# Probabilities times values as two matmuls of 64 queries per head

## The chip, the cores and the metric

The kernel runs on all 8 cores of one Trainium2 chip, as eight independent programs on different data. The metric is the device time of the slowest core, in microseconds (us). Of the cores' engines, TensorE (PE) multiplies matrices; its loads of weights are listed apart (PEld). VectorE (DVE), ScalarE (ACT) and GpSimd (POOL) do the rest, and SyncE (SP) issues the DMAs.

## The reference

The reference is a stack of eight small layers on an activation of 2 x 512 tokens x 128 features. The change touches one of them, a transformer of four layers with 16 query heads, 4 key and value heads, causal attention and a mixture of 8 experts:

```python
scores = jnp.einsum('bhqd,bhkd->bhqk', q, k) / jnp.sqrt(jnp.asarray(HD, x.dtype))
scores = scores + causal_bias
attn = jax.nn.softmax(scores, axis=-1)
out = jnp.einsum('bhqk,bhkd->bhqd', attn, v)     # HD = 64
out = out.transpose(0, 2, 1, 3).reshape(b, s, NH * HD)
```

All of it is float32. The line that computes `out` is the one that is written otherwise.

## The kernel before, in words

Each core holds one batch (512 tokens, four tiles of 128) and computes the first three transformer layers for all of its tokens; the last layer it computes for its own 128 tokens alone.

A sweep is one query tile of one group of four query heads that share a key head. Its work is cut into blocks, one for each key tile of 128 keys that the causal mask leaves: 136 blocks in all (40 for each of the first three layers, 16 in the last). One block goes through these steps:

- `score_block` (L1340 to L1347) makes the transposed scores of 128 keys against 4 heads x 128 queries in one bank of PSUM: a matmul of 512 columns, a mask where one is due (L1342, L1344), and a second matmul (L1347) that takes off each row's maximum. It waits for POOL's shift (L997).
- ScalarE takes the exponential into `probs_block` (L1691): 128 keys x 512 float32, 128 queries for each of the 4 heads.
- `block_values` (L1350 to L1371) multiplies. For each of the 4 heads the weights are that head's slice of `probs_block` (128 keys x 128 queries), and the moving operand is `v_ones` of this key tile: 64 value columns and one of ones, 65 in all. The result, 128 queries x 65, accumulates over the blocks of the sweep in bank 5 or 6 of PSUM. Every float32 matmul shows in the trace as two loads of weights and two matmuls (here called two passes), so a block has 8 loads and 8 matmuls at L1369. The last one signals `block_used`.

After the last block of a sweep VectorE divides by the sum that the column of ones gave (`sum_rec`, L2189, and `attn_out`, L2193), TensorE transposes the result (`turn_out`, L1377), and ScalarE copies it out (L1697).

The other steps on TensorE in these stages are the row scores for the maxima (`rows`, L1312 to L1322, read by VectorE at L2182), the projections of the next group or layer (L1034 to L1036, with the rotary embedding on VectorE and GpSimd behind them), the output projection (L1387) and, between the attention stages, the experts (L1034 to L1036 and L1427).

The order of all steps is written out ahead: `transformer_steps` gives each step a place in a list of slots, the list is sorted once, and every engine walks it and issues its share of each step. So TensorE's order is fixed, and each step waits by semaphores for what it reads. A wait that belongs to the first instruction of a step stands on its load of weights.

One earlier stage already uses 64 columns of weights. `values2` (L1208 to L1214) makes two matmuls one after the other, one for each of two heads, the first into PSUM partitions 0 to 63 and the second into 64 to 127, with 77 rows, 64 columns of weights and 256 moving columns of float32. In the trace's shapes this is 77\*64, where the first number is the rows and the second the columns of the weights.

Of the kernel before, what the change touches and what calls it, by code (L numbers as in the profile page):

```python
# [46 lines left out]
HPG = NH // NG  # L47
VC = HD + 1
ROT = 4
SBUFS, PBUFS = 2, 4  # L50
# [51 lines left out]
def first_of_pair(g):  # L102
    return g - g % 2
# [336 lines left out]
def number(part, *key):  # L440
    return NUMBER[part, key]
# [41 lines left out]
def experts_before(i, n):  # L483

    l, _, qt = SWEEPS[i]
    if l == LAST:
        return (LAST - 1, 1) if i in layer_sweeps(l)[:n] else None
    return (l, 0) if i in layer_sweeps(l)[NG * TPH:NG * TPH + n] else None


def transformer_program(nc, a, out):
    with ExitStack() as ctx:
        def sb(name, shape, dt=F32):
            return ctx.enter_context(nc.sbuf_tensor(name, shape, dt))
# [6 lines left out]
        bank = [psum[:, i, :] for i in range(8)]  # L501
# [58 lines left out]
        first = ExitStack()  # L560
# [117 lines left out]
        v_ones = sb("v_ones", [P, NG, NT, VC])  # L678
# [6 lines left out]
        probs_block = sb("probs_block", [P, PBUFS, 512])  # L685
# [83 lines left out]
        def tok(n):  # L769
            return slice(n * P, (n + 1) * P)  # L770
# [244 lines left out]
        def _(pe):  # L1015
# [334 lines left out]
            def block_values(b):  # L1350

                i, kb = BLOCKS[b]
                l, g, _ = SWEEPS[i]
                first, last = b == FIRST_BLOCK[i], b + 1 == FIRST_BLOCK[i + 1]
                pe.wait_ge(block_exp, b + 1)
                pe.wait_ge(v_ready, number("values_out", l, first_of_pair(g), kb // TPH))
                if first and i < 2:

                    pe.wait_ge(ctx_exp, number("context_probs", 4, 1, CPAIRS - 1))
                    pe.wait_ge(ctx_normed, number("context_normal", 4, 1))  # L1360
                    pe.wait_ge(masks_ready, 1)
                if first and i >= 2:
                    pe.wait_ge(oT2_ready, number("out", i - 2))
                if first and experts_before(i, 2):

                    pe.wait_ge(weighed, number("weigh", *experts_before(i, 2), NE - 1))
                for h in range(HPG):

                    mm = pe.matmul(bank[5 + i % 2][:, h * VC:(h + 1) * VC], probs_block[:, b % PBUFS, tok(h)], v_ones[:, g, kb, :],  # L1369
                                   start=first and h == 0, stop=last and h == HPG - 1)  # L1370
                mm.then_inc(block_used, 1)  # L1371

            def turn_out(i):
# [87 lines left out]
            for part, key in STEPS:  # L1461
# [48 lines left out]
                elif part == "gate3":  # L1510
                    first_product3("gate3", key[0], 0, gate3_full)
                elif part == "up3":
                    first_product3("up3", key[0], 1, up3_full)
                elif part == "turn3":
                    turn3(*key)
                elif part == "keys_values4":
                    keys_values4(*key)
                elif part == "query4":
                    query4(*key)
                elif part == "features":  # L1520
                    features(*key)
                elif part == "project":
                    project(*key)
                elif part == "rows":
                    rows(*key)
                elif part == "block":
                    score_block(*key)
                elif part == "values":
                    block_values(*key)
                elif part == "turn":  # L1530
                    turn_out(*key)
                elif part == "wo":
                    output_projection(*key)
                elif part == "route":
                    route(*key)
                elif part == "up":
                    expert_up(*key)
                elif part == "down":
                    expert_down(*key)
# [974 lines left out]
```

## Time and profile before

| | us |
|---|---|
| median of 3 runs | 833.7 |
| lowest and highest | 833.39, 834.9 |
| the profiled execution, its own time | 834.16 |
| its span on the slowest core (core 5) | 832.4 |
| spans of the 8 cores | 824.5 to 832.4 |

The profile is of one execution on the slowest core. The span is the time from its first to its last instruction; what lies around it is 1.8 us. In the rows further down, a duration of a TensorE instruction is from its start to its modelled end, and starts follow each other far faster than that, so what a matmul costs is read from the distance between starts: of a merged row with its count, (length of the row - length of one) / (count - 1).

### The profile page before, as it was taken

The page shows a single profiled execution, that of the slowest core. Times are in us where ns is not written, and L with a number is a line of the kernel's source. Part 1 is how long each engine was busy: PE and PEld are TensorE (multiplying, and loading weights), DVE is VectorE, ACT ScalarE, POOL GpSimd, SP SyncE. Part 2 cuts the span into 40 slices and gives each one's busy share as a digit, 9 for nine tenths or more (in the row PEclk, how much of TensorE's full clock was granted, in tenths as well). Part 3 has the DMA queues.
Part 4 walks back from the last instruction along what each step waited for, and adds up shares of the span by engine and source line. Part 5 has one row for each costly group of instructions (what it writes and reads, how often), then busy time and mean ns, then how long its engine had stood idle before and what let it go on. Part 6 is the DMA issues. An engine that isn't in the chain of part 4 may idle for free.

```text
span 832.4 us, 13608 instructions; the slowest of 8 cores (824.5 to 832.4 us)
## 1 busy us (share of the span) xinstructions
PE 687.4 (83%) x4675; PEld 615.8 (74%) x4675; DVE 526.4 (63%) x1445; ACT 351.3 (42%) x743; POOL 273.3 (33%) x388
## 2 busy tenths in 40 slices
PE   4978597266769789899999889999979989589858
PEld 2867475145758778798999779899978879367747
DVE  4453856773686596766578885675987645662453
ACT  2312354121445465555455564444555523353221
POOL 6222632111464055455202653450145320441000
PEclk9967599557789899799999897999999999689869
DMA  7200000002050000000041000001300003500004
GB/s 213 66 1 1 0 2 0 1 0 83 1 174 4 1 23 13 12 1 2 27 133 32 23 12 1 1 26 58 97 22 12 13 26 96 208 1 1 2 0 156
DMA packets 13277, 32.15 MB, mean 39 GB/s; under 512 B 2917, under 2 KB 6143, under 8 KB 13082
## 3 DMA queue, kind: packets, MB, share of 16 engines
q1 hardware_dynamic: 13210, 31.28, 11.9%
q8 instruction: 39, 0.64, 0.3%
q14 instruction: 28, 0.23, 0.1%
HBM read 31.21 MB, written 0.07 MB: 38 GB/s over the span
## 4 chain that ended last, share of the span: by engine, by line
PE 60%; DVE 18%; issue 9%; POOL 6%; ACT 5%; DMA 1%; SPq 0%; POOLq 0%; DVEq 0%; ACTq 0%
PE psum L1369 10%; PE psum L1034 4%; PE psum L1427 4%; PE psum L1035 3%; PE psum L1036 3%; PE psum L1387 3%; PE psum L1312 3%; PE psum L1347 3%; PE psum L1340 3%; DVE q_parts L2170 2%; DVE negmax L2182 2%; PE psum L1453 2%; PE psum L1111 2%; POOL rot_cos L985 2%; POOL rot_sin L984 2%
## 5 line engine op out<-in xcount | busy, mean ns | idle before, releaser
L1369 PEld LDWEIGHTS psum<-v_ones,probs_block 128*128 128x128 f32 x1088 | 148.8, 201 | 11.7 <-issue 0.8
L1369 PE MATMUL psum<-v_ones,probs_block 128*128 128x65 f32 x1088 | 143.0, 278 | 0.0
L1691 ACT ACTIVATE probs_block<-psum 128x512 f32<-128x512 f32 x136 | 81.1, 599 | 108.1 <-PE psum L1347 106.7
L2182 DVE TENSOR_REDUCE negmax<-psum 128x2 f32<-128x1024 f32 (+3 forms) x104 | 88.0, 849 | 33.4 <-PE psum L1322 12.6
L997 POOL TENSOR_TENSOR q_shift<-ident,negmax 64x256 fp32r<-64x256 f32 x104 | 67.7, 651 | 112.7 <-issue 57.1
L984 POOL TENSOR_TENSOR rot_sin<-rot_sin,rope 128x256 f32<-128x256 f32 x80 | 61.1, 764 | 98.0 <-DVE rot_sin L2155 96.9
L1312 PE MATMUL psum<-k_high,q_parts 128*128 128x512 f32 (+3 forms) x208 | 59.4, 369 | 12.5 <-DVE negmax L2182 7.8
L2170 DVE TENSOR_TENSOR q_parts<-rot_cos,q_parts 64x256 fp32r<-64x256 f32 (+1 forms) x112 | 60.0, 536 | 13.2 <-ACT q_parts L1683 11.2
L985 POOL TENSOR_TENSOR rot_cos<-rot_cos,rot_sin 128x256 f32<-128x256 f32 (+1 forms) x88 | 64.4, 732 | 6.9
L1340 PE MATMUL psum<-q_parts,k_high 128*128 128x512 f32 x136 | 63.8, 469 | 2.9 <-DVE y L2227 2.9
L1347 PE MATMUL psum<-q_shift,k_low 128*128 128x512 f32 x136 | 59.9, 440 | 4.7 <-POOL q_shift L997 4.7
L1682 ACT CAST q_shift<-rot_cos 64x256 fp32r<-64x256 f32 (+1 forms) x112 | 43.7, 390 | 39.8 <-POOL rot_cos L985 38.4
L1034 PE MATMUL psum<-x_high,w_high 128*128 128x256 f32 x192 | 58.5, 305 | 0.6 <-issue 0.6
L977 POOL TENSOR_TENSOR rstd<-var_eps,half_power 128x2 f32<-128x2 f32 (+1 forms) x16 | 11.1, 691 | 142.9 <-DVE var_eps L2060 142.9
L1035 PE MATMUL psum<-x_high,w_low 128*128 128x256 f32 x192 | 54.9, 286 | 0.0
L1036 PE MATMUL psum<-x_low,w_high 128*128 128x256 f32 x192 | 54.7, 285 | 0.0
L1427 PE MATMUL psum<-stream,hmo 128*128 128x128 f32 x384 | 51.8, 278 | 1.6 <-DVE hmo L2218 1.6
L2154 DVE TENSOR_TENSOR rot_cos<-psum,rope 128x256 f32<-128x256 f32 x80 | 33.5, 419 | 26.3 <-PE psum L1036 25.6
L1793 ACT ACTIVATE sil<-psum 128x512 f32<-128x512 f32 x48 | 28.7, 598 | 47.5 <-PE psum L1036 45.3
L1427 PEld LDWEIGHTS psum<-stream,hmo 128*128 128x128 f32 x384 | 46.7, 191 | 2.7 <-DVE hmo L2218 2.6
L1312 PEld LDWEIGHTS psum<-k_high,q_parts 128*128 128x128 f32 x208 | 34.0, 204 | 17.3 <-issue 9.9
L2218 DVE TENSOR_TENSOR hmo<-psum,sil 128x512 f32<-128x512 f32 x48 | 32.9, 686 | 20.6 <-ACT sil L1793 18.1
(367 smaller groups left out, 1632.2 us busy)
## 6 DMA issues: line engine op xcount, KB each, us to landing
stream<-in_expert_w SPq DMA_DIRECT2D x32, 384.0 KB, 3.2
stream<-in_expert_w SPq DMA_DIRECT2D x8, 768.0 KB, 5.9
aw<-in_attn_w SPq DMA_DIRECT2D x16, 224.0 KB, 2.5
wo_sb<-in_wo SPq DMA_DIRECT2D x4, 512.0 KB, 3.6
rope<-in_rope SPq DMA_DIRECT2D x1, 1024.0 KB, 5.3
nv_space<-in_nvw SPq DMA_DIRECT2D x1, 768.0 KB, 11.2
work<-in_l1wq SPq DMA_DIRECT2D x1, 512.0 KB
work<-in_l1wk SPq DMA_DIRECT2D x1, 512.0 KB
```

The lines of the kernel that those rows point to most:

```text
L984: link(pool.tensor_tensor(to_s, to_s, angle, ALU.mult))
L985: pool.tensor_tensor(to_c, to_c, to_s, ALU.add).then_inc(rope_done, 1)
L1034: pe.matmul(to, w[0], x_high[:, cols], start=True, stop=False)
L1035: pe.matmul(to, w[1], x_high[:, cols], start=False, stop=False)
L1036: return pe.matmul(to, w[0], x_low[:, cols], start=False, stop=True)
L1312: pe.matmul(to, q_parts[:, g, 2 * pair + e, query_cols_in_half(l, qt)], k_high[:, g, 0:n], start=e == 0 or not pair_in_bank(i), stop=False)
L1340: pe.matmul(to, k_high[:, g, tok(kb)], q, start=True, stop=False)
L1347: pe.matmul(to, k_low[:, g, tok(kb)], q_shift[:, g, :, query_cols_in_half(l, qt)], start=False, stop=True).then_inc(block_full, 1)
L1369: mm = pe.matmul(bank[5 + i % 2][:, h * VC:(h + 1) * VC], probs_block[:, b % PBUFS, tok(h)], v_ones[:, g, kb, :], start=first and h == 0, ...
L1427: mm = pe.matmul(bank[output_bank(l, h, e, n)][:, tok(t)], hmo[:, n % 2, c * HS + t * P:c * HS + (t + 1) * P], stream[:, e, 2 * FF2 + c * ...
L1691: nc.scalar.activation(probs_block[:, b % PBUFS, :], bank[2 + b % SBUFS], ACT.Exp).then_inc(block_exp, 1)
L2182: nc.vector.tensor_reduce(negmax[:, i % 3, 2 * pair:2 * pair + 2], scores, AX.X, ALU.max, negate=True).then_inc(max_done, 1)
```

## The change

In `block_values` each head's matmul is split into two. The first takes the first 64 queries as weights and writes PSUM partitions 0 to 63; the second takes the other 64 and writes partitions 64 to 127. Both have the same 65 moving columns of `v_ones`. A block so has 16 loads of 64 columns and 16 matmuls of 65 columns in place of 8 loads of 128 and 8 matmuls of 65. The waits, the signal on the last matmul, and the order of the steps are the same.

```diff
                 for h in range(HPG):
-
-                    mm = pe.matmul(bank[5 + i % 2][:, h * VC:(h + 1) * VC], probs_block[:, b % PBUFS, tok(h)], v_ones[:, g, kb, :],
-                                   start=first and h == 0, stop=last and h == HPG - 1)
+                    for part in range(2):
+                        mine = slice(64 * part, 64 * part + 64)
+                        mm = pe.matmul(bank[5 + i % 2][mine, h * VC:(h + 1) * VC], probs_block[:, b % PBUFS, tok(h)][:, mine],
+                                       v_ones[:, g, kb, :], start=first and h == 0, stop=last and h == HPG - 1)
                 mm.then_inc(block_used, 1)
```

## Rows read from the trace of the kernel before

**Rows 1.** The page: busy time, share, instructions; then the chain that ended last.

```profile
PE 687.4 (83%) x4675; PEld 615.8 (74%) x4675; DVE 526.4 (63%) x1445; ACT 351.3 (42%) x743; POOL 273.3 (33%) x388
...
PE 60%; DVE 18%; issue 9%; POOL 6%; ACT 5%; DMA 1%; SPq 0%; POOLq 0%; DVEq 0%; ACTq 0%
```

**Rows 2.** The chain of waits over the whole span, by line.

```profile
by line: PE psum L1369 9.7%; issue 9.4%; PE psum L1034 3.9%; PE psum L1427 3.8%; PE psum L1035 3.4%; PE psum L1036 3.4%; PE psum L1387 3.3%; PE psum L1312 3.2%; PE psum L1347 2.7%; PE psum L1340 2.6%; DVE q_parts L2170 2.5%; DVE negmax L218
```

**Rows 3.** Its pieces at L1369: low clock, full clock, the last (three blocks).

```profile
249.76 1.59 PE psum L1369 x8
252.47 0.84 PE psum L1369 x8
...
765.76 2.64 PE psum L1369 x24
```

**Rows 4.** Busy time by stretch (us, engines with counts, granted clock, DMA).

```profile
313.00:345.00 32.00, 27.61 (x190) 25.12 (x190) 25.19 (x57) 18.70 (x43) 19.82 (x27) 0.97 0.05 15
345.00:410.00 65.00, 63.13 (x446) 59.22 (x445) 43.01 (x119) 33.69 (x76) 28.18 (x41) 0.93 0.03 9
497.00:567.00 70.00, 68.27 (x456) 63.94 (x454) 44.43 (x122) 33.84 (x76) 28.79 (x42) 0.88 0.03 9
655.00:680.00 25.00, 24.36 (x182) 22.63 (x181) 10.95 (x26) 11.31 (x23) 7.17 (x11) 1.00 0.00 1
738.00:769.00 31.00, 29.96 (x202) 24.15 (x201) 14.27 (x32) 13.78 (x33) 6.71 (x12) 1.00 0.00 1
```

**Rows 5.** Waits of TensorE from 345 to 410 us: total, times, longest.

```profile
PE psum L1377 <- DVE attn_out L2193: 1.7, 2, 1.5
```

**Rows 6.** Timeline around one block: start, length, engine, line, shapes, count.

```profile
480.53 0.39 PE L1347 MATMUL psum<-q_shift,k_low 128*128 128x512 f32 x1
480.76 1.00 PE L1369 MATMUL psum<-v_ones,probs_block 128*128 128x65 f32 x8
481.54 0.30 PEld L1312 LDWEIGHTS psum<-k_high,q_parts 128*128 128x128 f32 x2
```

**Rows 7.** One matmul of L1369 alone: least, median, most ns.

```profile
L1369 PE MATMUL psum<-v_ones,probs_block x1088: 217/275/422, 241.4 to 768.1; 128*128 128x65 f32 x182
```

**Rows 8.** Timeline where two blocks follow each other at full clock.

```profile
267.70 1.90 PE L1369 MATMUL psum<-v_ones,probs_block 128*128 128x65 f32 x16
```

**Rows 9.** Timeline of TensorE's matmuls around the 64-column stage.

```profile
109.27 0.69 PE L1196 MATMUL psum<-keyB,work 128*128 128x154 f32 x4
109.89 0.65 PE L1213 MATMUL psum<-big,v 77*64 77x256 f32 x4
110.47 1.16 PE L1057 MATMUL psum<-v_small,bias_w 77*128 77x128 f32 x8
```

**Rows 10.** The loads of weights in the same stretch.

```profile
109.89 0.20 PEld L1213 LDWEIGHTS psum<-big,v 77*64 77x64 f32 x4 [0.16 <-issue]
110.47 0.97 PEld L1057 LDWEIGHTS psum<-v_small,bias_w 77*128 77x128 f32 x8 [0.38 <-issue]
```

**Rows 11.** One instruction of L1213, load and matmul, and one of L1196.

```profile
L1213 PEld LDWEIGHTS psum<-big,v x64: 132/136/137, 109.9 to 134.9; 77*64 77x64 f32 x64
L1213 PE MATMUL psum<-big,v x64: 379/379/430, 109.9 to 135.1; 77*64 77x256 f32 x64
L1196 PE MATMUL psum<-keyB,work x64: 292/293/462, 80.6 to 117.5; 128*128 128x154 f32 x64
```

**Rows 12.** Busy time by stretch where L1213 runs; before the counts, the length.

```profile
109.50:121.00 11.50, 11.50 (x89) 7.63 (x87) 9.19 (x13) 5.61 (x13) 2.25 (x1) 1.00 0.01 1
130.00:136.00 6.00, 5.12 (x36) 2.07 (x36) 3.45 (x12) 4.37 (x10) 0.00 (x0) 1.00 0.00 0
```

**Rows 13.** The longest wait ahead of a low-clock stretch, on TensorE's timeline.

```profile
343.82 0.69 PE L1377 MATMUL psum<-ident,attn_out 128*128 128x128 f32 x2 [2.33 <-DVE attn_out L2193]
```

**Rows 14.** Spans and mean granted clock of two cores.

```profile
core 0: 824.9 us, clock 0.890
core 5: 832.4 us, clock 0.881
```

## The prediction

> **What bounds the kernel now.** I read the chain of waits first, then the busy time by stretch, then the timeline of single blocks. The chain gives TensorE 60% of the span against 18% for VectorE [rows 1], and its largest line is L1369, the one that changes: 9.7% of 832.4 us, 80.7 us [rows 2]. The chain's pieces there are 82 between 249 and 768 us: 0.84 us for a block of 8 passes at full clock, about 1.6 us in the 9 that fell on the low clock, and a few that hold two or three blocks [rows 3]. 9 x 1.57 is 14 us; the other 66.6 us are 79 blocks. So 88 of the 136 blocks lie on the path that sets the end. The stretches say why: from 345 to 410, 497 to 567, 655 to 680 and 738 to 769 us TensorE is busy 97% of the time while VectorE is at 66% or less [rows 4], and in the first of these TensorE waits for 1.7 us in all [rows 5]. There a shorter block on TensorE is a shorter stage. From 313 to 345 us TensorE and VectorE are both near 80% [rows 4] and the chain goes to and fro; little can be had there.
>
> **What paces a block now.** The 16 passes of two blocks in a row take 1.90 us, one pass 0.275 us: (1.90 - 0.275) / 15 = 0.108 us from start to start [rows 7, 8]. The moving columns are not what takes it: the float32 passes of L1196 with 154 columns start every (0.69 - 0.292) / 3 = 0.133 us [rows 9, 11], 0.86 ns a column, so 65 columns would take 0.056 us. The pace is that of loading 128 columns of float32 weights. In one block: the first matmul starts at 480.76, the last 1.00 - 0.275 = 0.725 us later, and the next stage's load starts at 481.54 and needs its 0.11 us [rows 6]. From 480.76 to 481.65 the block holds TensorE for 0.89 us.
>
> **What the split costs and gives.** The trace has the same form in `values2`: two matmuls with 64 columns of weights, one into each half of the partitions, one after the other.
>
> *The two halves run side by side.* Four passes, two of each half, take 0.65 us, one 0.379 us [rows 9, 11]: the fourth starts 0.27 us after the first. At 0.86 ns a column 256 columns are 0.22 us, and four in a row would put the fourth start at 0.66 us. So the halves stream together. Their loads do too: of four loads, each 0.136 us long, the last starts 0.20 - 0.136 = 0.064 us after the first [rows 10, 11]; two of a half are therefore some 0.055 us apart, half of what 128 columns need. I take 0.057 us for a pass of each half, where a load (0.055) and a stream (0.056) are equally long.
>
> *Going over to 64 columns costs a pause.* The last pass of L1196 starts at 109.27 + 0.69 - 0.292 = 109.67; the load of L1213 starts at 109.89, 0.22 us later, of which 0.133 is the streaming. That leaves 0.09 us in which nothing starts. On the way back the last pass of L1213 starts at 109.89 + 0.65 - 0.379 = 110.16 and the load of L1057 at 110.47 [rows 9, 10]: 0.31 us, of which 0.22 is the streaming, so 0.09 again. Without a change of shape a load runs beneath the matmul ahead of it. After both pauses it stands open as well: 0.055 us on the way in, 0.11 us on the way out. The Trainium skill says so of the first (TensorEngine Tiling, section Tiling Modes, Key Properties): changing the mode, and not just the tile, drains the engine. It is the rule that speaks against this change, and by it alone, with no gain in the body, a block would be 0.89 + 0.35 us; the trace agrees with it and prices the drain at 0.09 us.
>
> The sum for a block: 0.09 (pause) + 0.055 (load) + 7 x 0.057 = 0.40 (starts of 8 passes of each half) + 0.056 (the last one's columns) + 0.09 (pause) + 0.11 (load of what follows) = 0.80 us, against 0.89. The first pause may begin up to 0.02 us earlier than I count, as L1347 and the first pass of L1369 start 0.23 us apart [rows 6]. I take 0.10 us saved per block. At the low clock a block's piece is 1.59 in place of 0.84 [rows 3]; scaled so, it saves 0.2 us.
>
> *Where it counts.* 79 x 0.10 + 9 x 0.2 = 9.7 us. Where blocks follow each other directly (one run of two per layer, one of three at the end), a pair of pauses and open loads falls away for each block but the first, some 0.3 us in each of five places on the path: another 1 us. I give back about a third. Some 13 of the 88 blocks lie in the stretches where VectorE is as busy, and what TensorE saves there comes out as its wait; and where TensorE is ahead, the transposes at L1377 will wait longer for VectorE's `attn_out` (1.7 us now [rows 5]). Net: -7 us.
>
> *What costs nothing.* The last matmul of a block ends some 0.2 us earlier, which VectorE's `sum_rec` gets; it adds nothing where TensorE is the limit. The 1,088 added pairs of TensorE instructions have to be issued: 32 in 0.46 us in a block. In `values2` 8 go out in 0.27 us [rows 9, 10], which is half that rate, so this is open; the queue is filled ahead while the 512-column matmuls run, which is the cover. No other engine and no DMA has anything added.
>
> **Bounds of a block.** From below: no pauses and 8 passes of 0.057, 0.46 us, saves 0.43 us; with 88 blocks (the 9 double) 42 us. From above: the halves one after the other, 16 passes: 0.09 + 0.055 + 15 x 0.057 + 0.056 + 0.09 + 0.11 = 1.26 us, 0.37 us more; 36 us longer. I stay near -0.10, as both the overlap and the pauses are seen in rows of the same form, on the same core, at full clock [rows 9 to 12].
>
> **Rivals.**
>
> *A: the halves don't keep pace at 65 columns.* In `values2` a pass streams 0.22 us, so loads and issue have all that time; here all must fit 0.057 us. The point of balance: 0.10 saved over 7 steps is 0.014 us, so above 0.071 us a pass (with 4 instructions) the change loses. With the halves fully in a row it is +36 us, 870 us; at half overlap (0.085 us) +0.1 a block, 843 us. For it: nothing in the trace shows 4 instructions in 0.057 us for long, and the halves share moving data and rows. Against it: the four loads of `values2` start within 0.064 us [rows 10], as fast as is needed. 0.12. The Trainium skill has a rule by which the loads would not overlap (TensorE: Matmul & The Clock Gate, section Part 3: Packing small matmuls): a load overlaps matmuls in flight only if its group of rows differs, and here both halves use all rows; by it the body would be that of the halves in a row. The four loads beside running matmuls in `values2` speak against it.
>
> *B: the clock.* Core 0 and core 5 do the same work; 0.890 against 0.881 of mean clock goes with 824.9 against 832.4 us [rows 14]. A wait of 2.33 us at 343.82 us stands ahead of transposes that take 0.69 us for two, which is the low clock [rows 13]. If idler time in TensorE (pauses, longer waits for VectorE) brings one or two more low-clock stretches on the slowest core, that is about +8 us and takes the gain: 835 us. Against it: where L1213 changes shape again and again the clock is at its full level throughout [rows 12]. 0.12.
>
> *C: the time goes into VectorE's waits.* The blocks shorten, but L1377, L1312 and L1347 wait for VectorE and GpSimd by as much: 832 to 833 us. For it: VectorE's 66% in the dense stretches is not small [rows 4]. Against it: 1.7 us of waiting in 65 [rows 5]. 0.10.
>
> *D: more than I count.* Pauses that hide in part behind waits, or fewer low-clock stretches: 815 us. 0.10.
>
> **How the numbers follow.** The forecast (0.56) is 834.16 - 7 = 827.2 us for the profiled execution; that one lies 0.5 us above the median, so 827 us. Its own range is 821 to 831. The 8-in-10 range reaches to D on one side and over B and part of A on the other: 815 to 838. No change is within 0.2%, 1.7 us, about what a measurement can tell. Faster: forecast 0.56, D 0.10, a third of C 0.04: 0.70. Same: half of C 0.05, a third of B 0.04: 0.09. Slower: A 0.12, two thirds of B 0.08, the rest of C: 0.21.
>
> **What would show it.** L1369 with 2,176 passes of shape 128\*64 and 65 columns; in a block, 16 starts within some 0.41 us (above 0.5 us, rival A); a gap of about 0.3 us ahead of the block, from L1347's start to the first load, where now the load starts at once; the next load 0.15 us behind the last start; the chain's piece at L1369 down from 0.84 to about 0.5 us with the rest at "issue"; TensorE's waits from 345 to 410 us still under 5 us; the slowest core's mean clock within 0.005 of 0.881. The prediction is wrong if the body paces above 0.071 us, if the pauses are above 0.14 us, or if the clock moves by more than that.

## The result and the profile after

The changed kernel takes 823.3 us (median of 4 runs, 822.46 to 823.78) against 833.55 us (4 runs, 832.81 to 834.9): a ratio of 0.9874, with a 95% interval of 0.9857 to 0.9891. That is 10.2 us less; 7 were forecast. The profiled execution took 823.52 us with a span of 821.0 us on its slowest core, now core 3. Some executions run slower, with one die at a lower granted clock; ratios and mean spans leave them out, the medians count all runs.

First the page of the changed kernel: busy time by engine, the chain by engine, and the two groups of L1370, the line that was L1369.

```profile
span 821.0 us, 15784 instructions; the slowest of 8 cores (815.0 to 821.0 us)
PE 665.8 (81%) x5763; PEld 550.1 (67%) x5763; DVE 526.7 (64%) x1445; ACT 350.2 (43%) x743; POOL 273.2 (33%) x388
...
PE 52%; DVE 19%; issue 12%; POOL 8%; ACT 6%; DMA 1%; SPq 0%; POOLq 0%; DVEq 0%; ACTq 0%
...
L1370 PEld LDWEIGHTS psum<-v_ones,probs_block 128*64 128x64 f32 x2176 | 76.8, 141 | 46.7 <-issue 45.1
...
L1370 PE MATMUL psum<-v_ones,probs_block 128*64 128x65 f32 x2176 | 95.2, 232 | 0.0
```

TensorE's share of the chain fell from 60% to 52% [rows 1]. In the chain by line, which follows, L1370 has 4.5% (37 us) where L1369 had 80.7 us [rows 2], and "issue" rose from 9.4% to 11.8% of the span, by 19 us. Neither number is the saving or the pause. The 37 us are the pieces of 57 blocks, where the chain of the kernel before went through 87. The 46.7 us of idle time ahead of the loads of L1370 are 0.34 us a block, and most of that passes while the 512 columns of L1347 stream.

```profile
by line: issue 11.8%; PE psum L1370 4.5%; PE psum L1428 4.1%; PE psum L1034 3.9%; PE psum L1036 3.4%; PE psum L1035 3.4%; PE psum L1388 2.9%; DVE q_parts L2171 2.8%; DVE negmax L2183 2.7%; POOL rot_cos L985 2.7%; PE psum L1312 2.7%; POOL ro
```

These are the pieces of "issue" over 5 us in the chain, first of the kernel before, then of the changed one:

```profile
517.71 5.50 issue
633.28 5.49 issue
```

```profile
359.05 6.14 issue
474.07 5.43 issue
510.19 6.14 issue
624.94 5.41 issue
```

Behind each stands a step of GpSimd (L997) that had been idle, while TensorE worked through two to three blocks. The two more of them make 12 of the 19 us, and no piece of "issue" stands right ahead of a piece of L1370. So the chain takes another way in part, more of it through VectorE and GpSimd (18% and 6% before, 19% and 8% now), and what a block costs has to be read from the timeline.

One block, on the timeline of the changed kernel (start, length, engine, line, shapes, count):

```profile
478.84 0.39 PE L1347 MATMUL psum<-q_shift,k_low 128*128 128x512 f32 x1
479.16 0.55 PEld L1370 LDWEIGHTS psum<-v_ones,probs_block 128*64 128x64 f32 x16 [0.36 <-issue]
479.16 0.69 PE L1370 MATMUL psum<-v_ones,probs_block 128*64 128x65 f32 x16
479.77 0.20 PEld L1378 LDWEIGHTS psum<-ident,attn_out 128*128 128x128 f32 x2
```

Before, the same way from the start of L1347 to a usable load of the next stage was 480.53 to 481.54 + 0.11: 1.12 us [rows 6]. Now it is 478.84 to 479.77 + 0.11: 1.04 us. The first load waits 0.32 us behind L1347's start, sixteen passes then start within 0.69 - 0.22 = 0.47 us, and the next load comes 0.15 us after the last of them. Over the 876 blocks of all 8 cores at full clock, worked out from single starts, the median from L1347's start to the next load is 0.94 us, against 1.01 us before. Where blocks follow each other without other work, the distance shows it directly. Of the changed kernel:

```profile
662.02 0.69 PE L1370 MATMUL psum<-v_ones,probs_block 128*64 128x65 f32 x16
662.64 0.50 PE L1340 MATMUL psum<-q_parts,k_high 128*128 128x512 f32 x1
662.97 0.40 PE L1347 MATMUL psum<-q_shift,k_low 128*128 128x512 f32 x1
663.30 0.69 PE L1370 MATMUL psum<-v_ones,probs_block 128*64 128x65 f32 x16
663.91 0.50 PE L1340 MATMUL psum<-q_parts,k_high 128*128 128x512 f32 x1
```

and of the kernel before, in the same place:

```profile
672.07 1.00 PE L1369 MATMUL psum<-v_ones,probs_block 128*128 128x65 f32 x8
672.88 0.48 PE L1340 MATMUL psum<-q_parts,k_high 128*128 128x512 f32 x1
673.19 0.39 PE L1347 MATMUL psum<-q_shift,k_low 128*128 128x512 f32 x1
673.42 1.00 PE L1369 MATMUL psum<-v_ones,probs_block 128*128 128x65 f32 x8
```

From block to block it is 1.28 us in place of 1.35: 0.07 us saved. The 79 blocks on the path at full clock are 5.5 to 6 us so, where 7.9 were worked out. What else the result holds is seen in the cores' spans. These are of the changed kernel; before, spans of 832.4 to 824.9 us went with clocks of 0.881 to 0.890 [rows 14].

```profile
core 3: 821.0 us, clock 0.887
...
core 5: 815.2 us, clock 0.897
```

**The clock has to be taken out first.** Each run lists the span and the mean granted clock of its 8 cores. The kernel before, in the 21 runs of the first job of experiments that were compared, has a mean span of 828.1 us at a mean clock of 0.886, and its own cores lie along a line: 0.900 goes with about 821 us, 0.882 with about 831 us. One straight line for each kernel, all of the same slope, through the spans over the clocks gives 4.9 us less for 0.01 more of clock, and an offset for each kernel: its span at equal clock (0.890). For this the changed kernel's mean clock is 0.892, its mean span 817.5 us. So 7.7 of the 10.6 us between the mean spans stand at equal clock, and 2.9 are clock. Below, "at equal clock" is this number; it is a comparison of averages and not of single stretches, so it can't place a microsecond. Fitted to one kernel alone the slope runs from 3.3 to 5.8 us for 0.01, so that an offset is uncertain by some 0.5 us where two kernels' clocks differ by 0.006, and by some 2 us where they differ by 0.016. The four runs of the changed kernel are those of the result above; the kernel before had a median of 833.55 us beside them and 833.67 us in the job.

### The profile page after: what moved, and what is told of

Read it like the earlier page. It is cut to its first block, busy times and chain, and to the rows that moved or that the text cites. A ratio compares the mean times of both kernels' runs of the same rounds, so it can differ in the third digit from the quotient of the medians.

```text
span 821.0 us, 15784 instructions; the slowest of 8 cores (815.0 to 821.0 us)
## 1 busy us (share of the span) xinstructions
PE 665.8 (81%) x5763; PEld 550.1 (67%) x5763; DVE 526.7 (64%) x1445; ACT 350.2 (43%) x743; POOL 273.2 (33%) x388
## 4 chain that ended last, share of the span: by engine, by line
PE 52%; DVE 19%; issue 12%; POOL 8%; ACT 6%; DMA 1%; SPq 0%; POOLq 0%; DVEq 0%; ACTq 0%
PE psum L1370 4%; PE psum L1428 4%; PE psum L1034 4%; PE psum L1036 3%; PE psum L1035 3%; PE psum L1388 3%; DVE q_parts L2171 3%; DVE negmax L2183 3%; POOL rot_cos L985 3%; PE psum L1312 3%; POOL rot_sin L984 2%; PE psum L1454 2%; PE psum L1347 2%; PE psum L1340 2%; PE psum L1111 2%
## 5 line engine op out<-in xcount | busy, mean ns | idle before, releaser
L1370 PEld LDWEIGHTS psum<-v_ones,probs_block 128*64 128x64 f32 x2176 | 76.8, 141 | 46.7 <-issue 45.1
L997 POOL TENSOR_TENSOR q_shift<-ident,negmax 64x256 fp32r<-64x256 f32 x104 | 67.3, 647 | 112.7 <-issue 60.5
L1370 PE MATMUL psum<-v_ones,probs_block 128*64 128x65 f32 x2176 | 95.2, 232 | 0.0
L1312 PE MATMUL psum<-k_high,q_parts 128*128 128x512 f32 (+3 forms) x208 | 60.4, 374 | 16.0 <-DVE negmax L2183 11.1
L1347 PE MATMUL psum<-q_shift,k_low 128*128 128x512 f32 x136 | 59.0, 434 | 4.8 <-POOL q_shift L997 4.8
L1312 PEld LDWEIGHTS psum<-k_high,q_parts 128*128 128x128 f32 x208 | 34.1, 204 | 23.6 <-issue 12.6
```

The costliest lines, as they stand in the source:

```text
L1312: pe.matmul(to, q_parts[:, g, 2 * pair + e, query_cols_in_half(l, qt)], k_high[:, g, 0:n], start=e == 0 or not pair_in_bank(i), stop=False)
L1370: mm = pe.matmul(bank[5 + i % 2][mine, h * VC:(h + 1) * VC], probs_block[:, b % PBUFS, tok(h)][:, mine], v_ones[:, g, kb, :], start=first ...
```

## Experiments

Three jobs ran, each on one chip, with the kernel before in the same rounds. In all traces kept from the second and third job the granted clock also stood at 0.81, for stretches of 3 to 29 us. The kernel before took 836.4 and 837.6 us there; its mean clock was 0.877 and 0.876, against 0.886 in the first job, but no trace of it was kept. The slope of the straight lines is 4.4 us for 0.01 in these two jobs. This is core 0 of the changed kernel in the third job, the seventh column of the busy times by stretch (behind the five engines) being the clock:

```profile
293.00:297.00 4.00, 3.86 (x29) 3.65 (x29) 3.80 (x10) 2.45 (x6) 1.26 (x1) 0.81 0.23 57
588.00:594.00 6.00, 6.00 (x47) 6.00 (x47) 5.21 (x17) 2.12 (x5) 0.69 (x1) 0.81 0.24 70
```

Both are expert stretches in which TensorE is busy throughout. The Trainium skill (TensorE: Matmul & The Clock Gate, section Part 1) names such a limit, 13/16 of the clock for a whole die under dense matmuls of three or more cores. The 0.81 agrees with its level; that it comes with such a load does not hold throughout, as the traces of the first job have the same load on all 8 cores and no stretch at 0.81. Medians are compared within a job only.

### The order of the halves

```diff
-                for h in range(HPG):
-                    for part in range(2):
+                for part in range(2):
+                    for h in range(HPG):
```

> The same 16 matmuls per block, but all four heads of the lower half first, then all four of the upper. Theory 1 (the two halves stream side by side because neighbours in the order belong to different halves; the engine looks only a few instructions ahead): here a half's eight passes stand in a row, so they run one half after the other, 15 x 0.058 us = 0.87 us from the first start to the last in place of the 0.46 us of the changed kernel; 0.41 us more for each of some 88 blocks on the path is 36 us: about 859 us, slower than the kernel before. Rival 2 (each half has a queue of its own, filled far ahead, so the order of the two does not matter): the body stays 0.46 us and the time is that of the changed kernel, 823 us. Between the two, a look-ahead of some 10 instructions would give a body of 0.6 to 0.8 us and 835 to 850 us.

Measured: 833.74 us, a ratio of 0.9995 (0.9975 to 1.0015). The timeline of this kernel:

```profile
481.78 0.40 PE L1347 MATMUL psum<-q_shift,k_low 128*128 128x512 f32 x1
482.11 0.97 PE L1370 MATMUL psum<-v_ones,probs_block 128*64 128x65 f32 x16
483.01 0.39 PE L1034 MATMUL psum<-x_high,aw_high 128*128 128x256 f32 x1
```

Sixteen starts take 0.97 - 0.22 = 0.75 us, against 0.47 us with the halves in turn and 0.87 us for a strict row. Single starts show the upper half's first load 0.290 us after the block's first, when three matmuls and two loads of the lower half had not started: the engine took an instruction of the other half past five that stood ahead of it. So the halves run fully beside each other only if they are neighbours in the order. These are the same instructions in the same numbers as in the changed kernel, with the same pauses; the order alone takes the gain away. Rival 2 has fallen. Theory 1 has the mechanism, less the overlap at the seam: the body lies between the two, in the 0.6 to 0.8 us named for a look-ahead of some ten instructions.

The time, 833.74 us, is 25 us below theory 1's and below the 835 to 850 us of the case between. The block is 0.28 us longer than in the changed kernel, which 88 blocks would make 25 us, and the kernel is only 10.4 us slower. About 6.5 us of the rest are in the clock: 0.902 on the mean against 0.892. At equal clock it is 9.2 us above the kernel before and 16.9 above the changed one. TensorE also waits less: 135 us in all, in the mean over the cores, against 150 us in the changed kernel and 140 us in the kernel before.

Where the clock came back can be read from one stretch, on core 0 of the kernel before and core 0 of this one, in this order:

```profile
338.00:352.00 14.00, 12.23 (x57) 11.52 (x57) 8.34 (x22) 5.98 (x14) 5.04 (x8) 0.63 0.01 1
```

```profile
338.00:352.00 14.00, 11.39 (x118) 8.99 (x117) 10.45 (x25) 7.48 (x17) 7.51 (x12) 1.00 0.07 18
```

The kernel before is at 0.63 there, mostly at the lower level of 1.2 GHz, just behind TensorE's longest wait in this stage (2.32 us on this core, 2.33 us on core 5) [rows 13]. With the longer block the wait at the same place is 2.07 us, and the full level of 2.4 GHz is kept.

### Half of the heads

```diff
-                    for part in range(2):
-                        mine = slice(64 * part, 64 * part + 64)
+                    size = 64 if h < 2 else P
+                    for part in range(P // size):
+                        mine = slice(size * part, size * part + size)
```

> Heads 0 and 1 of each block as halves, heads 2 and 3 as full matmuls of 128 queries. Theory 1 (each change between the two shapes costs 0.09 us of pause and an open load): the block pays both changes as in the changed kernel but saves on two heads alone: 0.09 + 0.055 + 3 x 0.058 + 0.056 + 0.09 + 0.11 + 3 x 0.112 + 0.165 = 1.08 us against 0.89 us before; 88 blocks on the path make it 14 to 18 us slower than before, 848 to 851 us. Rival 2 (the pauses are hidden or cost little, the gain comes from the body): half of the gain of the changed kernel, about 828 us.

Measured: 833.91 us, a ratio of 0.9985 (0.9967 to 1.0003); 8.1 us above the kernel before at equal clock.

```profile
480.92 0.39 PE L1347 MATMUL psum<-q_shift,k_low 128*128 128x512 f32 x1
481.23 1.04 PE L1371 MATMUL psum<-v_ones,probs_block 128*64 128x65 f32 x12
482.08 0.59 PE L1312 MATMUL psum<-k_high,q_parts 128*128 128x384 f32 x2
```

From L1347 to L1312 it is 1.16 us against 1.04 before (to the load it was 1.01 us [rows 6], and 0.03 from there to its matmul): 0.12 us longer, though two of four heads run in half the time. With the pauses a matter of nothing it would have been shorter. So the pauses are paid, and rival 2 falls on the trace. In the total theory 1 is wrong by 15 us: the block is 0.06 us shorter than worked out, and the clock rose to 0.902 here too. The median alone would have said that splitting half of the heads is neutral.

### Quarters

```diff
-                    for part in range(2):
-                        mine = slice(64 * part, 64 * part + 64)
+                    size = 32 if True else P
+                    for part in range(P // size):
+                        mine = slice(size * part, size * part + size)
```

> Four matmuls of 32 queries per head, each into its own quarter of the partitions: 32 loads and 32 matmuls per block. Theory 1 (a pass is now held by the stream of 65 float32 columns, 0.056 us, and no longer by the load, and the engine can issue the instructions): loads of 32 columns take half of 0.055 us and are hidden, the body stays near 0.46 us, the open loads at the start get 0.03 us shorter; 821 to 824 us, as the changed kernel. Rival 2 (issue: 64 instructions in 0.46 us are one every 7 ns, and the engine does one in 10 ns or more over such a length): a body of 0.64 us or more, 0.18 us more per block, about 839 us.

Measured: 820.37 us, a ratio of 0.9814 (0.9776 to 0.9851), just under theory 1's range and far from rival 2's.

```profile
480.14 0.66 PE L1371 MATMUL psum<-v_ones,probs_block 128*32 128x65 f32 x32
```

32 passes start within 0.66 - 0.22 = 0.44 us, 0.02 us less than the halves. 64 instructions in that time are one each 7 ns, and they keep pace, so issue is no limit at half that rate either. That a load of half the width changes almost nothing fits theory 1, by which the stream of 65 columns now holds a pass. At equal clock it is 8.2 us below the kernel before, where the halves are 7.7 below. The 3 us between the medians of the two jobs did not come back in the third:

> Four matmuls of 32 queries per head. Theory 1 (0.02 us less per block than halves, at equal clock 0.5 us in all): within 2 us of the changed kernel of this job. Rival 2 (it is better than the halves by what the first job's medians showed): 3 us less or more.

Measured in the third job: 830.25 us, a ratio of 0.9915 (0.9889 to 0.9942), beside 830.61 us for the halves. Theory 1 holds.

### The last layer alone, the first three layers alone

The condition of the split is `l == LAST` in the one and `l < LAST` in the other; all else is as before.

```diff
+                    size = 64 if l == LAST else P
```

> The change in the last layer's 16 blocks alone; the first three layers as before. Theory 1 (the gain is local, some 0.08 us for each block that TensorE holds up and 0.5 us where three follow each other): the stretch from the first to the last of the 16 blocks falls from 28.9 to 27.4 us on every core, all else stays, and the time is 831.5 to 832.5 us. Rival 2 (about half of the gain of the changed kernel came from fewer stretches at the low clock, also behind the last block, where nothing was changed and the mean over the cores fell from 65.4 to 63.4 us): with the 16 blocks alone changed, the part behind them falls as well, and the time is 829 to 830.5 us.

Measured: 830.79 us, a ratio of 0.9951 (0.9923 to 0.9978), between the ranges of the two. The stretch from the first to the last of the 16 blocks, worked out from the starts of single matmuls, fell from 28.9 to 27.4 us in the mean over the cores, as theory 1 has it. The part behind the last block's start fell as well, from 65.4 to 63.0 us, as rival 2 has it, and in the kernel with the halves one after the other, whose last layer is slower, it is 63.3 us. So the 2 us behind the attention are no saving of the shorter blocks. The granted clock of that part is 0.84 in the kernel before and about 0.86 in the other three (the changed kernel, the one with the halves one after the other, this one): it rose though nothing was changed in that part. What in the work ahead brings this is not shown.

> The change in the first three layers' 120 blocks, the last layer's 16 as before. With the last layer alone changed the median fell by 2.9 us and by 2.2 us at equal clock. Theory 1 (the savings add up): 10.2 - 2.9 = 7.3 us below the kernel before, 826 us; at equal clock 5.5 us less. Rival 2 (part of it is the clock's pattern, which does not add up): 822 to 824 us or 829 to 831 us, with a mean clock that differs by over 0.005 from that of the changed kernel.

Measured, in the second job: 833.44 us against 836.4 us, a ratio of 0.995 (0.9934 to 0.9967). At equal clock it is 6.6 us, with 2.2 us for the last layer alone: 8.8 us together, against 7.7 and, in the third job, 9.3 us for both. By the ratio it is 4.2 us, where theory 1 worked out 7.3. The savings add up at equal clock, within the 1 to 2 us that these numbers differ from job to job; the medians don't.

### Pairs of blocks

```diff
-                at(start + b - base + 0.2, "values", b)
+                left = FIRST_BLOCK[i + 1] - 1 - b
+                at(start + (b + left % 2) - base + 0.2, "values", b)
```

> The changed kernel with the values of a sweep's blocks done in pairs: where an odd number of blocks of the sweep is left behind a block, its values are put off to the place of the next block's, so that the two follow each other directly. TensorE changes shape 76 times in place of 130. Theory 1 (what holds the gain down are the two pauses and the open loads around each run of 64-column passes, 0.35 us together): 54 of them fall away, some two thirds on the path: 12 us less than the changed kernel, about 811 us. Rival 2 (delaying a block's values, and with it the return of its buffer, makes ScalarE and TensorE wait for each other): no gain or a loss, 823 to 830 us.

> The same pairing in the kernel before, with full matmuls of 128 queries: the control. Theory 1 (there is no change of shape to save): 833 to 835 us, as the kernel before. Rival 2 (the new order helps or hurts by itself): over 2 us away from 833.6 us, to either side, and the same difference then stands in the paired kernel with halves.

Measured, in the second job: 825.16 us with halves, a ratio of 0.9878 (0.9861 to 0.9894), and 847.46 us with full matmuls, a ratio of 1.0116 (1.0082 to 1.015). By the time alone the halves in pairs are in rival 2's range, not at 811 us. The control was not neutral: the new order costs, as its rival 2 has it. The waits of TensorE on core 7 of the paired kernel with full matmuls (total, times, longest) show for what:

```profile
PE psum L1313 <- DVE negmax L2183: 17.1, 20, 1.8
```

In the kernel before it was 7.7 us in 12 waits, of 1.2 us at most, on this core, at what was L1312. The values of a block used to stand between two steps of row scores and covered VectorE's maximum; put off, they leave it bare. At equal clock the order costs 4.7 us with full matmuls, and the halves in pairs are 16.4 us below the kernel before. Between the two lie 21 us, against 8 to 9 us for the split in the old order: the 54 runs of halves that fall away, with two changes of shape each, are worth some 12 us, as theory 1 says, and the order takes back a part. This takes it that the order costs as much with halves as with full matmuls, which no run shows apart; TensorE's waits for the maxima are long in both (18 to 19 us in the mean over the cores).

One pair on the timeline, from the repeat:

```profile
661.84 0.40 PE L1348 MATMUL psum<-q_shift,k_low 128*128 128x512 f32 x1
662.17 1.15 PE L1371 MATMUL psum<-v_ones,probs_block 128*64 128x65 f32 x32
663.29 0.50 PE L1341 MATMUL psum<-q_parts,k_high 128*128 128x512 f32 x1
```

Two blocks take 1.45 us from L1348 to the next matmul, where a single one takes 0.94 (662.97 to 663.91 of the changed kernel). Without the 0.23 us of L1347 the second of two single blocks adds 0.71 us, the second of a pair 0.51; and the load behind it that stands open, some 0.1 us, falls away too. That makes 0.3 us for each pair. The repeat, in one job with the changed kernel itself:

> The changed kernel itself, on the same chip and in the same rounds as the three below, since the paired kernels ran on a chip whose granted clock also stood at 0.81 for part of the time. Theory 1 (the gain is the same wherever it runs): a ratio to the kernel before of 0.986 to 0.989. Rival 2 (the gain depends on the chip's clock): a ratio above 0.991.

> Halves, with the values in pairs of blocks. Theory 1 (saved changes of shape, taken on the path): 6 to 10 us less than the changed kernel of this job, a ratio to the kernel before of 0.975 to 0.980. Rival 2 (the pairing loses elsewhere what it saves, as the paired kernel with full matmuls was 1.2% slower than the kernel before): within 2 us of the changed kernel of this job.

Measured: the changed kernel 830.61 us, a ratio of 0.991 (0.9877 to 0.9942); the pairs 823.66 us, a ratio of 0.9838 (0.9815 to 0.9862). 7 us less than the changed kernel, with intervals that don't meet: the pairs beat both kernels, and by 6 to 10 us as theory 1 has it, though the ratio is not as low as it says. The changed kernel's own ratio lies between its two theories; the intervals of the two jobs just overlap. Here the mean clock was the same before and after, 0.876, and the mean span fell by 9.0 us (9.3 at equal clock): the gain came again, the help of the clock did not.

> Both: four matmuls of 32 queries per head, and the values in pairs. At the same granted clock the quarters took 0.5 us less than the halves and in the median 3 us less. Theory 1 (both savings stand beside each other): 808 to 811 us. Rival 2 (in runs twice as long the issue of 128 instructions no longer keeps pace, 7 ns each): the body of a pair above 0.95 us and the time at or above that of the paired halves.

Measured, in the second job: 824.81 us, a ratio of 0.9866 (0.9846 to 0.9886), far above theory 1's 808 to 811 us. The 64 passes of a pair start within 0.90 us, below rival 2's 0.95: issue keeps pace, but the time is that of the paired halves.

> Quarters, with the values in pairs of blocks. Theory 1 (as the paired halves, and 0.5 to 1 us less): the fastest of the four, a ratio to the kernel before of 0.974 to 0.979. Rival 2 (as the paired halves or slower): a ratio above that of the paired halves.

Measured, in the third job: 829.77 us in the median of four runs, 822.28 and 824.04 us in the two lowest; there is no ratio, and neither theory is decided. In both jobs it is 17.2 us below the kernel before at equal clock, where the paired halves are 16.4 and 16.3. That the quarters add something to the pairs is not shown.

## Why the prediction was right, and where its steps missed

- **The halves stream side by side: right.** The changed kernel shows a pass of each half every 0.058 us (0.057 was taken). The sixteen starts lie within 0.47 us where 0.41 was written, as the first pass of each half is logged with its load and the second starts only 0.11 us later. That this hangs on their order was not in the prediction; it speaks only of two halves "one after the other". With the halves apart the change loses its gain.
- **The two pauses: right.** 0.32 us from L1347's start to the first load (0.3 was given), 0.15 us from the last start to the next load (0.15). Rows of a stage that was not changed gave both. The Trainium skill's rule of the drain (TensorEngine Tiling, section Tiling Modes) agrees with this trace, at 0.09 us a change. Its other rule, by which a load overlaps matmuls only of another group of rows (TensorE: Matmul & The Clock Gate, section Part 3), does not agree: sixteen loads of halves that use all rows start within 0.41 us beside the sixteen matmuls. Nor does the kernel before, where the load of L1312 starts at 481.54, 0.055 us behind the start of L1369's last pass [rows 6].
- **The size of a block's saving: too large by a quarter.** 0.07 to 0.08 us in place of 0.10. Two terms failed. The rounding up from 0.89 - 0.80 = 0.09 us, as the first pause might begin up to 0.02 us earlier, had no ground: the pause begins where it was first counted. And the new block comes to 0.82 us, not 0.80: 0.09 + 0.47 (first load to last start) + 0.15 + 0.11, where the second term was 0.055 + 0.40. 79 x 0.075 is 5.9 us, in place of 7.9. At the lower clock it was too small: worked out from single starts over all cores, the way from L1347 to a usable load is 2.13 us before and 1.84 after, 0.3 us in place of 0.2, and 9 such blocks are 2.7 us in place of 1.8. The two errors cancel but for a microsecond.
- **The give-back for waits: right in kind, the place missed.** It was put at the stretches where VectorE is as busy. But in the dense stage, from 343 to 406 us on the changed kernel's slowest core, TensorE waits 5.2 us for `attn_out` and 1.9 us for the maxima, where it waited 1.7 us in all [rows 5]; under 5 us had been forecast, so this sign failed. Over the whole kernel, in the mean over the cores, the waits for `attn_out` and for the maxima rose from 19.2 to 26.7 us; 3.7 us had been given back. The waits of that stage:

```profile
PE psum L1378 <- DVE attn_out L2194: 5.2, 5, 1.8
PE psum L1312 <- DVE negmax L2183: 1.9, 2, 1.1
```

- **Net: -7 us forecast, -7.7 us at equal clock (-9.3 in the third job), -10.2 us in the median.** That the forecast lies so near the number at equal clock is in part luck. The saving was worked out for 88 blocks and a give-back of a third, while all 136 became shorter and the waits grew by twice what was given back; the chain, which had 87 blocks on it, now has 57, so the path is not a fixed set of blocks from which a saving can be summed.
- **The clock: the step that failed.** It was to stay within 0.005 of 0.881 on the slowest core, and more than that was named as a sign of being wrong; it is 0.887. Among the rivals it stood as a loss: idler time in TensorE would bring more time at the lower level. In the mean over the cores it went the other way, from 0.886 to 0.892, worth about 3 us of the result, which rival D named ("fewer low-clock stretches") and the sum left out. In the third job it did not move (0.876 both) and the median gain was 7.0 us. Why the changed kernel's waits bring less of the lower level isn't shown: the two kernels with longer blocks have more clock still (0.902) and, with 135 and 137 us, less waiting, which fits the rival's rule, while the changed kernel, which waits more, goes against it. On the slowest cores the clock fell ahead of the dense stage (0.97 to 0.89) and rose in it (0.93 to 0.97), in the next layer's (0.88 to 0.92) and at the end (0.83 to 0.85).
- **Issue as an open cost: right, nothing to pay,** as the quarters show at twice the rate.
- **The chain's piece at L1370: 0.5 us was forecast, with the rest at "issue"; both wrong.** It is 0.62 us, and nothing stands at "issue" ahead of it. A piece runs from the modelled end of L1347 to that of the last pass: 0.23 + 1.00 - 0.39 = 0.84 us before [rows 6], 0.32 + 0.69 - 0.39 = 0.62 us now. So the pause ahead of the block lies beneath L1347's modelled length, and the one behind it beneath that of the last pass. One such piece:

```profile
734.92 0.62 PE psum L1370 x16
```

## What to carry to other kernels

The float32 matmuls with 65 moving columns were paced by their loads of weights, 0.11 us each, where the columns alone need 0.056 us. Splitting the weights into halves or quarters of the output partitions brought the pace to 0.058 us, provided that neighbours in the order belong to different parts. A run in the other shape costs about 0.35 us here, in and out together, against a body that shrinks by some 0.4 us, so the runs have to be long: gather them, and check what the moved work had covered. Compare kernels by span at equal granted clock beside the median, since the clock gave 3 to 8 us here, more than some of the changes were worth. And don't read a saving from a line's share of the chain: the chain may have taken another way.

## What the runs showed of the hardware that was not expected

- The engine takes an instruction of the other half past five that stand ahead of it, matmuls included: with the four heads of one half first, the other half's first load starts 0.290 us into a block and its first matmul 1 ns later, when five of the eight passes have started; the sixth starts at 0.344 us. How far it looks in other mixes was not tried.
- 32 quarter passes with their loads, 64 instructions, go out in 0.44 us.
- Blocks 0.2 us longer than those of the kernel before (1.23 us from L1347 to the next matmul, against 1.04), 136 of them, left its median unchanged, as the mean granted clock rose from 0.886 to 0.902. At equal clock they cost 9.2 us.
- TensorE's granted clock at 0.81 for stretches of 3 to 29 us, in two jobs out of three, each job on a chip of its own.
